# Two cells, 32 steps: the start-up loads issued from two engines instead of one

**Profile.** One profiled execution on the slowest core, in us unless ns is written; L12 is line 12 of the kernel. 1 busy time (PEld: TensorE's weight loads), 2 busy tenths in 40 slices (PEclk: granted clock), 3 DMA queues, 4 the chain that ended last, 5 costly groups with the idle time before them and its releaser, 6 DMA issues.

```text
span 165.4 us, 10891 instructions
## 1 busy us (share of the span) xinstructions
PE 136.5 (83%) x4100; PEld 124.4 (75%) x4100; DVE 152.4 (92%) x940; ACT 113.4 (69%) x631; POOL 85.4 (52%) x267
## 2 busy tenths in 40 slices
PE   0068999989989989989988998999999998999642
PEld 0067888878878888888887888988888887888531
DVE  1778899999999999999999999999999999999973
ACT  5765667777676766777777767686777767676640
POOL 4834356555545556555564555656465555555430
PEclk9999975585895675595585567558586569655555
DMA  3880000000000000000000000000000000000000
GB/s 76 289 341 6 6 6 15 11 6 20 4 18 6 20 4 7 21 4 22 6 20 2 20 4 20 8 4 22 6 20 4 16 6 20 6 8 20 4 16 18
DMA packets 5724, 4.67 MB, mean 28 GB/s; under 512 B 4772, under 2 KB 4900, under 8 KB 5672
## 3 DMA queue, kind: packets, MB, share of 16 engines
q1 hardware_dynamic: 5672, 3.98, 8.0%
HBM read 2.93 MB, written 1.05 MB: 24 GB/s over the span
## 4 chain that ended last, share of the span: by engine, by line
PE 52%; DVE 23%; ACT 11%; issue 7%; DMA 3%; SPq 2%; DVEq 0%
PE ps_c_first L285 17%; PE ps_c_other L285 14%; ACT t L439 8%; PE ps_r L285 6%; DVE ps_q_odd L575 5%; PE ps_i L285 5%; PE ps_z L285 4%; DMA whh<-whh_dram 3%; DVE ps_c_other L575 3%; PE ps_h L285 3%; DVE ps_q_even L575 3%; ACT sp L429 3%; DVE cub L575 2%; DVE ps_c_first L575 2%; DVE p L734 2%
## 5 line engine op out<-in xcount | busy, mean ns | idle before, releaser
L285 PE MATMUL ps_c_first<-t,cp 128*128 128x32 bf16 (+1 forms) x768 | 35.1, 187 | 12.3 <-ACT t L439 10.3
L285 PEld LDWEIGHTS ps_c_first<-t,cp 128*128 128x128 f16 x768 | 28.2, 104 | 18.7 <-ACT t L439 14.7
L285 PE MATMUL ps_c_other<-t,cp 128*128 128x32 bf16 (+1 forms) x768 | 35.0, 188 | 4.4 <-ACT t L439 2.6
L285 PEld LDWEIGHTS ps_c_other<-t,cp 128*128 128x128 f16 x768 | 28.3, 104 | 9.4 <-ACT t L439 5.7
L226 POOL TENSOR_TENSOR base_d<-sp,drive 128x64 f32<-128x64 f32 x64 | 19.1, 319 | 24.1 <-DVE t L579 24.1
L579 DVE TENSOR_TENSOR t<-t 128x64 f16<-128x64 f32 x128 | 28.8, 225 | 2.7 <-ACT t L439 0.7
L439 ACT ACTIVATE t<-ps_q_odd 128x64 f32<-128x64 f32 x64 | 14.3, 223 | 15.6 <-DVE ps_q_odd L575 13.4
L429 ACT ACTIVATE sp<-p 128x64 f32<-128x64 f32 x64 | 15.7, 247 | 10.3 <-DVE p L734 10.3
L285 PE MATMUL ps_r<-xhl,wih 128*128 128x32 f16 x384 | 15.2, 183 | 8.6 <-DVE wih L575 8.5
L285 PE MATMUL ps_r<-h,whh 128*128 128x32 f16 x384 | 20.3, 187 | 0.9 <-DVE whh L575 0.9
L231 POOL TENSOR_TENSOR base_q<-sq,base_d 128x64 f32<-128x64 f32 x64 | 20.5, 321 | 1.0 <-ACT sq L429 0.6
(11 more groups left out here) (100 smaller groups left out, 403.0 us busy)
## 6 DMA issues: line engine op xcount, KB each, us to landing
out_dram<-outb SPq DMA_DIRECT2D x15, 64.0 KB, 1.6
x<-x_dram SPq DMA_DIRECT2D x1, 896.0 KB, 8.0
wih<-wih_dram SPq DMA_DIRECT2D x2, 384.0 KB, 3.4
whh<-whh_dram SPq DMA_DIRECT2D x2, 384.0 KB, 5.8
coup<-coup_dram SPq DMA_DIRECT2D x1, 256.0 KB, 6.3
x<-x_dram SPq DMA_DIRECT2D x1, 128.0 KB, 2.3
out_dram<-outb SPq DMA_DIRECT2D x2, 32.0 KB, 1.5
cond<-cond_dram SPq DMA_DIRECT2D x1, 32.0 KB, 1.8
```

Source lines behind the costliest of these rows:

```text
L285: return pe.matmul(ps[:, half * B : (half + 1) * B], w[:, k, tile * P : (tile + 1) * P], mov, start=start, stop=True, skip_group_check=True)
```

**Timings so far.**

| what | value |
|---|---|
| time, median of 3 | 167.02 us (166.9 to 167.15) |
| the profiled execution: its own time, its span | 167.21 us, 165.4 us |
| PE busy | 136.5 us (83%) |
| DVE busy | 152.4 us (92%) |
| ACT busy | 113.4 us (69%) |
| POOL busy | 85.4 us (52%) |
| chain that ended last, by engine | PE 52%, DVE 23%, ACT 11%, issue 7%, DMA 3%, SPq 2% |
| first matmul of the loop's first stage (`ps_c_first`<-`t`,`cp`) starts at | 14.58 us |

**Reference program.**

```python
def cell(h, x):                                   # first scan, 32 steps
    gi = x @ W_ih + b_ih                          # 256 -> 768
    gh = h @ W_hh + b_hh                          # 256 -> 768
    r, z = sigmoid(i_r + h_r), sigmoid(i_z + h_z)
    n = tanh(i_n + r * h_n)
    return (1.0 - z) * n + z * h
x = x + scan(cell, cond_2048, x)

def _derivative(q, p, drive, coupling, bias):     # second scan, 4 of these per step
    dq = q - q ** 3 / 3.0 - p + drive + tanh(q) @ coupling.T + bias
    dp = EPSILON * (q + ALPHA - BETA * p)
    return dq, dp
x = x + scan(rk4_step, (cond_2048, cond_2048), x)   # q_trace
```

**Change tried.** The conditioning input, the first x, the neuron bias and the biases are now issued from ScalarE's queue, ahead of its first activation; the sync engine issues `wih`, `whh`, coupling and the rest of x with nothing ahead of them. `biases` still waits for the memset of `brow`. Sizes, destinations, semaphores and all compute stay.

```diff
--- before.py
+++ after.py
@@ -169,14 +169,8 @@
         @block.sync
         def _(sp):
 
-            sp.dma_start(cond[:, :], cond_in).then_inc(ld_state, 16)
-            sp.dma_start(x[:, 0 : XFIRST * W], x_in[:, 0:XFIRST, :].rearrange("p t w -> p (t w)")).then_inc(ld_x0, 16)
-
-            sp.wait_ge(brow_zero, 1)
-            sp.dma_start(brow[0:P:32, :], biases_in).then_inc(ld_b, 16)
-            sp.dma_start(wih[:, 0, :], wih_in[:, 0, :]).then_inc(ld_wih[0], 16)
-            sp.dma_start(fbias[:, :], fbias_in).then_inc(ld_fb, 16)
-            sp.dma_start(wih[:, 1, :], wih_in[:, 1, :]).then_inc(ld_wih[1], 16)
+            for k in range(2):
+                sp.dma_start(wih[:, k, :], wih_in[:, k, :]).then_inc(ld_wih[k], 16)
             for k in range(2):
                 sp.dma_start(whh[:, k, :], whh_in[:, k, :]).then_inc(ld_whh[k], 16)
             sp.dma_start(coup[:, :, :], coup_in).then_inc(ld_coup, 16)
@@ -470,6 +464,11 @@
             def recovery_kept():
                 affine(pacc_p[:, :], p0[:, :], P_OF_P0).then_inc(pacc_p_ready, 1)
 
+            act.dma_start(cond[:, :], cond_in).then_inc(ld_state, 16)
+            act.dma_start(x[:, 0 : XFIRST * W], x_in[:, 0:XFIRST, :].rearrange("p t w -> p (t w)")).then_inc(ld_x0, 16)
+            act.dma_start(fbias[:, :], fbias_in).then_inc(ld_fb, 16)
+            act.wait_ge(brow_zero, 1)
+            act.dma_start(brow[0:P:32, :], biases_in).then_inc(ld_b, 16)
             act.wait_ge(picks, 1)
             act.activation(tr[:, 0:B], pick_both[:, :], ACT.Tanh).then_inc(tables, 1)
 
```

**Predicted.** The prediction took the start-up's chain of waits through the load of whh as the bound; of 1.55 us of waiting removed, 0.45 would reach the loop: 167.02 - 0.45 = 166.6 us, range 165.9 to 167.5.

**Outcome.** Run time went up by 2.2%.

The changed kernel takes 170.59 us (median of 4 runs, 170.49 to 171.33), against 167.05 us before on the same chip: the ratio is 1.0222, with a 95% interval of 1.0193 to 1.0252. (Each ratio in this document comes from the single runs of both kernels, so it can differ a little from the quotient of the two medians.) The kernel is slower by 3.5 us. The profiled execution took 170.53 us, with a span of 168.7 us; before it was 167.21 and 165.4, so the two profiled executions differ by 3.3 us, and all of that lies inside the span.

A forecast was written before the change was run, and what follows sets the result against it.

The forecast's parts named there:

- the change acts only on the start-up, the loop is untouched: Whole kernel: only the first 14.6 us change; the loop's 150 us of PE, VectorE and ScalarE in turn stay.
- the load of `whh` is issued about 2.1 us earlier and lands at 7.7 instead of 9.31: Start-up, sync engine: four issues fewer ahead of whh make it land 1.6 us earlier, removing ScalarE's 1.55 us wait.
- the table load follows the four issues, and the first split of `wih` on ScalarE moves from 5.57 to about 6.1: Start-up, ScalarE: table load ends near 3.8 instead of 2.0; whh is started at 8.45, 0.85 us earlier than before.
- The same bytes still go first: Start-up, DMA loads: the reason given for whh landing 1.6 us earlier, at 7.7 us, when issued about 2.1 us earlier.
- VectorE sets the pace: Start-up, VectorE: wih splits from 6.95 end near 9.5, whh's low parts then keep their 2.24 us; 0.45 us reaches the loop.
- The way to the other side: Start-up, ScalarE: issues queue behind the table load, small loads land over 1 us later, 167.5 us; slower by over 0.2%: 0.26.

**Why the prediction was wrong.**

**The main cause.** The prediction was 166.6 us, a small gain; the kernel took 170.59. The biases, 12 KB, landed at 8.0 us instead of 3.7, because 1.5 MB of weights were now issued ahead of them and the same DMA engines serve both queues. ScalarE takes the biases before the weights, so the weights, already landed or about to, had to wait for the biases. This is shown from both sides. With the small loads left on ScalarE's queue and only the weights held back to 2.36 us, the biases landed at 4.15 and the kernel took 167.17 us, within 0.2% of before. With the two queues swapped at the same moments the biases landed at 8.27 and it took 170.33 us. With the biases put back on the sync engine ahead of the weights, which then start 1.5 us later, it took 166.36 us.

**Step: the change acts only on the start-up, the loop is untouched.** Right. From the first matmul of the loop's first stage to the end it was 150.82 us before and after.

**Step: the load of `whh` is issued about 2.1 us earlier and lands at 7.7 instead of 9.31.** Right in its numbers, though not in the reason it gave for the landing (see the next step). It was issued at 1.64 instead of 3.71 us and landed 5.9 us later, at 7.5, and ScalarE's wait of 1.55 us for it is gone. But ScalarE came to it only at 10.83, so `whh` lay ready for 3.3 us and its earlier landing, by 1.8 us, was of no use.

**Step: the table load follows the four issues, and the first split of `wih` on ScalarE moves from 5.57 to about 6.1.** This step failed. It left the small loads the landing times that they had with nothing large ahead of them, and asked only when ScalarE was free to use them: their later landing was put at nothing, without a reason. The biases landed 4.3 us later, and the first split of `wih` started at 8.78. "The same bytes still go first" was the prediction's reason for the landing of `whh`, and it does not hold either: the small loads' bytes used to go ahead of the weights, and now they come beside and behind them. The place of the table load was right (3.26 to 4.54 us, later than the 3.8 forecast for its end, in part because the issue of the biases took 1.08 us instead of 0.64), but it is not what held ScalarE up in the changed kernel, which waited for the first x (1.28 us) and the biases (1.15 us) after it. How sound the rest of the step was shows in the run that held only the weights back: there the biases landed at 4.15, the table load again ended at 4.52, and the first split of `wih` started at 6.14.

The profile before held a warning. The neuron bias, 1 KB, was issued right behind the first half of `wih` and took 3.0 us to land, where the conditioning input, 32 KB, issued ahead of all, took 1.8. After the change it took 6.1 us, so a small size alone did not make a load quick.

**Step: VectorE sets the pace, with one `wih` split at 1.91 us beside GpSimd and one at 0.94, and `whh`'s low parts start at 9.5 instead of 9.99.** The mechanism was right and its effect under-sized. The sum was off even on its own terms: started at 6.95, the two splits, which took 2.78 us together before, end at 9.73 and not at 9.5, which leaves a gain of 0.26 us and 166.8 us; and a first split of `wih` on ScalarE at 6.1 puts the end of the second at 8.3, not at the 8.45 it was given. Both slips are small beside the miss. Before, the slowed split was the first one, and part of its excess was hidden: VectorE stood idle for 0.76 us after the second. Now it was the second, at 1.96 us and with `whh` waiting behind it. With GpSimd's bias work cut to 64 columns that split took 0.96 us and the kernel 169.30 us, so 1.3 us of the 3.5 come back when that overlap is taken away. (In the traces the stretch from the biases' split to the start of the loop fell by 1.19 us, from 9.85 to 8.66.) They are not a separate cause: the overlap lies there because the biases are late. With only the weights held back, GpSimd's operation (6.38 to 8.02 us) lay beside the first split again.

The sum, from the traces: `whh`'s low parts started on VectorE at 12.84 instead of 9.99 us (+2.85) and took 2.69 instead of 2.24 (+0.45), together the 3.30 us by which the loop starts later. The prediction had a start at 9.5 and 2.24 us.

**The way to the other side.** The prediction's strongest way to a slower kernel had the small loads late because their issue would wait behind the table load, over 1 us, for 167.5 us in all. They were late, but not for that: the conditioning input was issued at 0.74 us, as early as before (0.73), and still landed at 4.3 instead of 2.5. The prediction weighed no way in which the weights themselves delay the small loads.

On what two queues share, the Trainium skill, page "DMA: Bandwidth & Descriptors", section "Issuing engines are not separate DMA queues", says that loads started from different engines run on the same 16 DMA engines and interleave, so a second issuing engine saves only the time of issuing. The runs here agree: with the queues swapped the time moved by 0.3 us, from 170.59 to 170.33, and the biases stayed late (8.27 us).

On VectorE beside GpSimd, the Trainium skill, page "SBUF — State Buffer", section "SBUF: two separate sides", says that the two share a port pair as an exclusive lock when VectorE has two SBUF inputs and GpSimd reads SBUF too, and that the one that starts first keeps it for its whole instruction while the other waits. For the second `wih` split the trace agrees roughly: GpSimd's subtraction ended at 12.09 us, VectorE's split took 0.96 us when it ran clear of it, which would end it at 13.05, and it ended at 12.92. Not every overlap goes that way: with GpSimd's bias work cut short, its scaling of the coupling (9.85 to 10.70 us) began before VectorE's first `wih` split (10.00 to 11.05), which then took only 1.05 us instead of 0.96. Here the measurement decides, and which pairs of operations block each other stays open.

**What to carry to other kernels.**

A second issuing engine does not make a second path: order the loads over both queues by when they are needed, and put a small load that stands first in an engine's program order ahead of the large ones. Here the large ones could start 1.5 us later than in the changed kernel at no cost. Before moving loads, write down for each the moment it is issued and what goes out before it on any queue; a landing time measured with nothing large ahead does not carry over. When a wait is removed from a chain, look up what its engine consumes just before that point: here weights that landed 1.8 us earlier were worth nothing behind a late 12 KB.

**What the runs showed of the hardware.**

In the changed kernel a small load landed within 0.5 us of the weight load issued at the same moment from the other queue, whether it had 1 KB or 128 KB. (The table has the moment of issue and the moment of landing, from the timeline and each tensor's time from issue to landing.)

| small load, ScalarE's queue | issued, landed us | weights, sync engine's queue | issued, landed us |
|---|---|---|---|
| conditioning input, 32 KB | 0.74, 4.3 | `wih` half 0, 384 KB | 0.73, 4.1 |
| first x, 128 KB | 1.17, 6.2 | `wih` half 1, 384 KB | 1.2, 6.0 |
| neuron bias, 1 KB | 1.65, 7.7 | `whh` half 0, 384 KB | 1.64, 7.5 |
| biases, 12 KB | 2.15, 8.0 | `whh` half 1, 384 KB | 2.1, 8.5 |

With the queues swapped the small loads were up to 0.8 us ahead of the weights issued with them: the conditioning input landed at 3.5 us, `wih` half 0 at 4.2.

Part of this may be the two queues taking turns. The DMA queues of the kernel after from 3 to 4 us (packets, MB, share of 16 engines; q10 is ScalarE's queue):

```profile
q1 hardware_dynamic: 131, 0.35, 88.6%
q10 hardware_dynamic: 119, 0.04, 15.1%
```

Nearly one packet for one, yet 0.04 MB against 0.35, since the small loads' packets are small. The Trainium skill, page "DMA: Bandwidth & Descriptors", section "Queues, rings and completion order", has each DMA engine go round between its queues packet by packet, and the nearly equal counts agree with that. The conditioning input, the first x, the neuron bias and each half of a weight are all 128 rows, so with one small row for one large row a small load would be done only when the weight half beside it is. That fits the first three lines of the table; it is an account of these traces and was not tested by a run with fewer rows.

It does not fit the biases, which are four rows. With the neuron bias moved behind them, they should by such turns have followed the first x (6.3 us) at once, but they landed at 7.5, 5.9 us after their issue, as they had with the neuron bias ahead of them, and from 5.5 to 6.5 us ScalarE's queue moved 11 packets against the other's 129. What they waited for stays open. With the weights held back, a lead of 0.23 us over the first of them was enough: the biases, with the other small loads issued still earlier, came in 2.0 us after their issue began.

In the kernels before and after, the issue of the biases took 1.08 us on ScalarE's queue and 0.64 us on the sync engine's; that of each other small load took 0.40 to 0.45 us on ScalarE's and 0.39 to 0.43 us on the sync engine's.
